# Reordering the last node phase of a graph network and moving the first gather indices of each pass

### What is the reference?

```python
h = relu(layernorm(x))
# two layers (H = 4 heads of 32):
q, k, v = h @ Wq + bq, h @ Wk + bk, h @ Wv + bv
alpha = sum(q[dst] * (k[src] + e)) / sqrt(32)          # e = edge_weight * We
w = softmax of alpha over the edges of one dst
h = segment_sum((v[src] + e) * w, dst) + h @ Ws + bs
# then
x = x + h
h = relu(layernorm(x))
summand = tensor_product(h[src], edge_attr_9, w0..w4)  # e3 irreps 32x0e + 32x1o
x = x + segment_sum(summand, dst) / sqrt(10)
```

### Which lines change?

In kind 2, the first five operations of the next batch (denominators to e part) run between aggregate and inverse of the current one; the wait for the loads (`xl`) moves from denominators to with skip. The counts of the semaphore `ch` follow. The index tile `idx` is now one tile for the whole program, and the first two groups of indices of a pass are loaded at the start of the first node phase (for pass 0) or at the end of the pass before (for passes 1 and 2).

```diff
+        idx = top.enter_context(nc.sbuf_tensor("idx", [P, 2 * RING * C], I32))
...
+        FIRST = 5 if kind == 2 else 0
...
         @block.sync
         def _(sp):
+            if kind == 0:
+                first_indices(sp, env["att"], env["idx"], env["src_p"])
...
-                act.wait_ge(ch, (2 * m + q) * per + per)
+                act.wait_ge(ch, (2 * m + q) * per + (per + FIRST))
...
+                lead = 2 if kind == 2 and n else 0
...
                 def denominators():
-                    dve.wait_ge(xl[q], (m + 1) * (16 * loads))
                     if n:
-                        after(0)
+                        after(-2 * lead)
...
                 def with_skip():
                     after(6)
+                    dve.wait_ge(xl[q], (m + 1) * (16 * loads))
...
             def batch(m, q, n, last):
                 if kind == 2:
-                    for _, step in steps(m, q, n):
+                    now = [step for _, step in steps(m, q, n)]
+                    ahead = [] if last else [step for _, step in steps(*following(m, q), min(n + 1, 2))][:FIRST]
+                    if n == 0 and not q:
+                        for step in now[:FIRST]:
+                            step()
+                    for step in now[FIRST:N_ROWS + N_STAT] + ahead:
+                        step()
+                    if last:
+                        dve.wait_ge(ch, (2 * m + q) * per + (N_ROWS + N_STAT))
+                        dve.nop(nofuse=True).then_inc(ch, FIRST)
+                    for step in now[N_ROWS + N_STAT:]:
                         step()
                     return
...
+def first_indices(sp, S, idx, src_p):
+
+    for q in range(2):
+        sp.dma_start(idx[:, q * RING * C:(q + 1) * RING * C], src_p[:, q * RING * C:(q + 1) * RING * C]).then_inc(S["idx"][q], 16)
...
-    indices(0, 0, RING)
-    indices(0, 1, RING)
     over_chunks(NT, group)
+    if L < 2:
+        first_indices(sp, S, idx, src_p)
```

More of the change, by code:

```diff
@@ L661, in denominators @@
                 def denominators():
-                    dve.wait_ge(xl[q], (m + 1) * (16 * loads))
                     if n:
-                        after(0)
+                        after(-2 * lead)
                     dve.tensor_scalar(den[:, :, :], tab(D, H), 1e-30, None, ALU.max).then_inc(ch, 1)
                 def reciprocals():
-                    after(1)
+                    after(1 - lead)
                     dve.reciprocal(rec[:, :, :], den[:, :, :]).then_inc(ch, 1)
                 def weight_sums():
-                    after(2)
+                    after(2 - lead)
                     dve.tensor_tensor(pwr[:, :, :], tab(D + H, H), rec[:, :, :], ALU.mult).then_inc(ch, 1)
@@ L679, in e_part @@
                 def e_part():
-                    after(3)
+                    after(3 - lead)
                     p4 = pwr[:, :, :].unsqueeze(3).to_broadcast((P, KB, H, CH))
@@ L685, in both @@
                 def both():
-                    after(5)
+                    after(5 - lead)
                     if kind == 1 and n:
@@ L727, in shift @@
                 def shift():
-                    after(N_ROWS + 3)
+                    after(N_ROWS + FIRST + 3)
                     dve.scalar_tensor_tensor(out=nb[:, q, :], in0=mv[:, q, :, 0], scalar=-1.0, in1=rs[:, q, :],
@@ L844, in attention_pass @@
     kv_d = env["kv_d"][L]
+    idx = env["idx"]
     name = f"e{L}_"
@@ L855, in attention_pass @@
         kv = sb("kv", [P, RING * C, 2 * D])
-        idx = sb("idx", [P, 2 * RING * C], I32)
         oh = sb("oh", [P, 2 * T, P], BF16)
```

### What did one profiled run look like?

How to read it: one execution, slowest core, us unless ns; L and a number is a source line. 1 busy time by engine, 2 the same in 40 slices (tenths; PEclk the granted TensorE clock), 3 DMA queues, 4 the chain that set the end, 5 groups by cost and what they waited for, 6 DMA issues and landing times. The chain is left out here.

```text
span 6752.2 us, 132880 instructions
## 1 busy us (share of the span) xinstructions
PE 4447.8 (66%) x26486; PEld 3313.5 (49%) x26486; DVE 5912.7 (88%) x16168; ACT 3504.4 (52%) x11229; POOL 4565.0 (68%) x4814
## 2 busy tenths in 40 slices
PE   4666666777777666666677777733556666666668
PEld 3455555655666545555566666621233333333336
DVE  4678888999999867888889999978889999999996
ACT  5333344444444223334444444446677777777775
POOL 2477777777777157777777777715777777777770
PEclk7799999999999978899999999967999999999999
DMA  5433333333333343333333333333222222222222
GB/s 204 146 107 106 107 107 107 107 107 107 107 107 106 91 132 107 107 106 107 107 106 107 107 106 107 107 99 97 60 60 60 61 60 61 61 61 61 61 59 78
DMA packets 311508, 650.66 MB, mean 96 GB/s; under 512 B 94408, under 2 KB 169687, under 8 KB 309450
## 3 DMA queue, kind: packets, MB, share of 16 engines
q0 software_dynamic: 217104, 581.09, 30.3%
q1 hardware_dynamic: 82394, 48.94, 2.5%
q10 hardware_dynamic: 11232, 12.47, 0.7%
HBM read 571.58 MB, written 70.59 MB: 95 GB/s over the span
## 5 line engine op out<-in xcount | busy, mean ns | idle before, releaser
L828 POOL DMA_INDIRECT e_kv<-kv,e_idx x3126 | 2962.1, 948 | 966.6 <-issue 902.6
L1458 PE MATMUL m_agg<-m_vals,m_oh 128*128 128x352 f32 x3708 | 1257.1, 476 | 916.6 <-DVE m_vals L1515 916.5
L828 POOL DMA_INDIRECT m_hv<-h_planar,m_idx x1563 | 1474.9, 944 | 483.6 <-issue 460.2
L991 PE MATMUL e_agg<-e_vals,e_ohf 128*128 128x136 f32 x7488 | 1234.9, 304 | 472.7 <-DVE e_vals L1146 427.2
L1458 PEld LDWEIGHTS m_agg<-m_vals,m_oh 128*128 128x128 f32 x3708 | 660.2, 191 | 1513.1 <-issue 1251.8
L991 PEld LDWEIGHTS e_agg<-e_vals,e_ohf 128*128 128x128 f32 x7488 | 1011.9, 200 | 652.2 <-ACT e_vals L1058 414.7
L1069 ACT ACTIVATE e_qw<-e_q_ps 128x12 f32<-128x12 f32 x1248 | 239.4, 192 | 2003.1 <-DVE e_prod L1129 1989.5
L981 PE MATMUL e_q_ps<-qtab,e_ohT 128*128 x7488 | 1137.2, 292 | 24.3 <-ACT e_ohT L1044 23.7
L981 PEld LDWEIGHTS e_q_ps<-qtab,e_ohT 128*128 128x128 f32 x7488 | 1021.2, 204 | 37.9 <-issue 37.0
L1129 DVE TENSOR_TENSOR e_prod<-e_kv,e_q_ps 128x384 f32<-128x384 f32 x1248 | 679.5, 544 | 340.5 <-SPq L799 288.2
L970 PE MATMUL e_ohT_ps<-ident_b,e_oh 128*128 128x128 bf16 x3744 | 444.4, 230 | 726.5 <-DVE e_oh L1114 723.7
(11 more groups left out here) (182 smaller groups left out, 5806.8 us busy)
## 6 DMA issues: line engine op xcount, KB each, us to landing
e_kv<-kv,e_idx POOLq DMA_INDIRECT x3126
kv<-n_kvs POOLq DMA_DIRECT2D x28, 896.0 KB, 4.9
m_hv<-h_planar,m_idx POOLq DMA_INDIRECT x1563
n_xin<-x_p SPq DMA_DIRECT2D x28, 448.0 KB, 4.2
skip<-n_kvs POOLq DMA_DIRECT2D x28, 448.0 KB, 5.6
n_sin<-skip SPq DMA_DIRECT2D x28, 448.0 KB, 4.9
slot_coef<-o_co SPq DMA_DIRECT2D x5, 2496.0 KB, 7.7
m_co<-slot_coef ACTq DMA_DIRECT2D x78, 156.0 KB
```

Source lines behind the costliest of these rows:

```text
L828: pool.indirect_dma_start(out=ring[:, s, :], out_offset=None, in_=table, in_offset=bass.IndirectOffsetOnAxis(ap=idx[:, q * RING * C + s:q ...
L991: last = pe.matmul(agg[:, ch % 2, 0:OW], ohf[:, ch % 2, r, :], vals[:, ch % 2, r, :], start=(r == 0), stop=(r == C - 1))
L1458: last = pe.matmul(agg[:, ch % 2, 0:MW], oh[:, ch % 2, r, :], vals[:, ch % 2, r, :], start=(r == 0), stop=(r == C - 1))
```

### How fast was the old version?

| what | value |
|---|---|
| time, median of 3 runs | 6757.03 us (6754.56 to 6761.21) |
| time of the profiled execution | 6753.87 us |
| its span | 6752.2 us |
| busy, VectorE / GpSimd / TensorE / ScalarE | 88% / 68% / 66% / 52% |
| gathers of the attention passes (L828) | x3126, mean 948 ns |
| gathers of the message pass (L828) | x1563, mean 944 ns |
| GpSimd, 4700 to 4800 us (message pass) | 75.62 us busy, 81 instructions |
| idle of GpSimd ahead of one such gather | 0.30 us, put down to "issue" |
| index issues of SyncE at a pass start, two | 0.82 us |

### Faster or slower?

Change in run time: -0.23%.

The kernel with the change took 6741.43 us (median of 10 runs, 6737.31 to 6744.09); beside it the kernel before took 6756.2 us (6752.75 to 6761.21). The ratio is 0.9977, 95% interval 0.9967 to 0.9987: 14.8 us less, and more than the spread of the runs. The profiled execution spans 6739.7 us where the one before spanned 6752.2.

A forecast was written before the change was run, and what follows sets the result against it. Gathers were taken to pace the passes, VectorE with its load and square-root waits the last node phase. Savings of 7.5 - 0.8 + 4.8 + 7.5 - 2 = 17 us gave 6740 us, range 6732 to 6748.

The forecast's parts named there:

- The covered square root: Last node phase: five operations of the next batch cover about 13 square-root holes of 0.37 us, saving 4.8 us.
- The load wait: Last node phase: moved behind the five operations, the wait for loads falls from 11.5 to 4 us, saving 7.5 us.
- the prediction's strongest rival: Last node phase: overlapping loads take 13 us, earlier gathers give nothing, about 6767 us; chances slower 0.03, within 0.2% 0.30.
- The store of x1: Last node phase: the shift comes 2.6 us later, so the residual may wait for this store, costing 2 us.
- The indices: Start of all three passes: indices loaded a phase earlier let gathers start 2.5 us sooner each, saving 7.5 us.
- The 0.8 us for the two index issues: First node phase: two index issues stand ahead of the weights on the same queue, costing 0.8 us.

### Why was the prediction right in its time, and wrong in its parts?

The main cause of the gain is that the wait for the loads of the last node phase moved from the denominators, which don't use the loaded rows, to the addition that does. With the early indices alone the kernel took 6752.4 us and the phase 163.3; with the wait moved as well, and the old order of operations, they took 6739.8 and 150.3; with the five operations ahead on top of that 6741.4 and 151.8. The kernel before took 6756. The reordering that the change is named after adds nothing that can be seen, and without the moved wait it made the kernel 41 us slower than before.

- **The time.** 6740 us was forecast, 6741.43 measured, inside the range of 6732 to 6748. The forecast for the last node phase added up to 10.3 us (4.8 for the square root, 7.5 for the loads, 2 off for the store), and the phase became 10.7 us shorter. That this agrees is luck: errors of several us in the terms cancelled.
- **The covered square root, put at 4.8 us, is the step that failed.** The prediction let five operations of the next batch run while ScalarE takes the square root, and booked the covered holes as a gain beside that of the load wait. The waits did go, from 6.5 to 0.4 us, but the two gains are not independent: the five operations now stand ahead of the shift, so that less of VectorE's work lies between a shift and the use of the buffer that it frees, 9.9 us instead of 13.4. With the old order all 6.5 us of holes stayed, no load or store was waited for, and the phase was 150.3 us against 151.8 with the change. So the reordering cost 14.5 us in new waits (5.4 for loads, 9.1 for stores) and gave some 13 back, in covered holes and in closer starts.
- **The load wait.** That a load is ready 10.76 us after the shift held: 10.8 to 11.4 us in the kernel with the change. So the prediction's strongest rival, loads of 13 us and no gain from earlier gathers, fell. The wait was to shrink from 11.5 to 4 us and shrank to 5.4. What the prediction didn't ask is what the wait would be if only its place moved: with the old order the addition came 13.4 us after the shift, later than the load, and the wait was zero.
- **The store of x1, put at 2 us, measured 9.1 us.** The residual, the addition of x that writes x1, must wait until the store of two batches earlier has emptied its buffer. The prediction named this wait but did not work it out from rows. The store lands 13.2 us after the shift; in the old order the residual came after 14.5 us and never waited, in the new one it waited in 12 of 14 batches. The store hangs on the shift only by the kernel's order: in one batch of the change x1 is finished at 4568.60 us, with the end of the residual, but GpSimd issues its store at 4580.71, behind the store of h, which waits for normalising. Issuing it first was not tried.
- **Two gains were not in the sum** and made up for this: the first denominators no longer wait for the first load (7.35 us from the start of the phase down to 4.1, a gain of 3.2 that the moved wait gives by itself), and instructions that don't wait on the one directly ahead start closer to it, 0.42 us in a batch that no load or store holds up and an estimated 4.4 us over the phase (its 10.7 us less what the waits and the start account for).
- **The indices, put at 7.5 us less 0.8.** The mechanism was that the first gather of a pass sets its end. A delay does pass through: with the first gathers held back by 41.1 us in sum, the kernel took 39.3 us longer. The size was off: the first gather starts 0.7 us after the start of a pass, not at once, so it comes 1.8 and not 2.5 us closer, 5.4 in all. With the indices early alone the kernel took 6752.4 us against 6756.4, a difference of 4.0 us that is smaller than its own interval. That an earlier start gains rests on the message pass, 2.9 to 3.1 us shorter in all four profiles with early indices; in the attention passes a gain of 1.8 us is not shown.
- **The 0.8 us for the two index issues** fits the traces. VectorE's first use of the weights comes 9.4 to 9.9 us after the start of the first node phase in the four profiles with these issues, and 9.3 and 8.6 us in the two without (the kernel before, and the one with its gathers held back): 0.7 us later on average.

What stays open is why the whole first node phase grew by more. It took 150.1 to 152.9 us in the four profiles with the issues and 149.7 and 148.6 in the two without. The kernel with the change took 152.2 us; in it TensorE was busy for 0.90 of the 4 us from 136 to 140 us, and its granted clock was 0.50 in the next 2 us, the lower of its two levels (1.2 GHz), and back at 1.00 from 144 us. In the kernel before, it was busy for 2.13 us of the same stretch and stayed at 1.00, the upper level (2.4 GHz). But the kernel with the moved wait and the old order took 151.4 us with a clock of 1.00 in 135 to 155 us, so the clock is not all of it.

### What carries over to other kernels?

Before instructions are reordered to cover a wait, put each wait at the first instruction that needs the data: that alone gave the whole gain of the phase here, 13.0 us (163.3 to 150.3). When operations are moved ahead of the point that frees a buffer, count for every transfer that hangs on that point how long after it the result is needed, in the new order as in the old; a store that is waited for two batches later counts like a load. An effect too small for the spread can be enlarged: delaying the gathers by 41 us showed that a delay passes through, 39.3 us of it. That an earlier start gains as much does not follow from it and has to be looked for in the stages, where here only one pass of three showed it.

### What did the runs show of the hardware?

In these traces the distance between two VectorE instructions goes with whether the second waits for the first. The kernel before, v part, e part, both and with skip; e part waits on nothing of v part, while both and with skip each wait on the one ahead:

```profile
4478.32 1.08 DVE L677 TENSOR_TENSOR n_t<-otab,n_rec 128x896 f32<-128x896 f32 x1
4479.32 1.08 DVE L683 TENSOR_TENSOR n_t<-n_we_o,n_pwr 128x896 f32<-128x896 f32 x1
4480.44 1.09 DVE L689 TENSOR_TENSOR n_t<-n_t 128x896 f32<-128x896 f32 x1
4481.57 1.09 DVE L698 TENSOR_TENSOR n_t<-n_t,n_sin 128x896 f32<-128x896 f32 x1
```

The kernel with the change, e part followed by inverse, and shift followed by both, where nothing waits on the one directly ahead:

```profile
4474.85 1.08 DVE L688 TENSOR_TENSOR n_t<-n_we_o,n_pwr 128x896 f32<-128x896 f32 x1
4475.86 0.19 DVE L731 RECIPROCAL n_rs<-n_sd 128x7 f32<-128x7 f32 x1
4476.08 0.17 DVE L735 SCALAR_TENSOR_TENSOR n_nb<-n_mv,n_rs 128x7 f32<-128x7 f32 x1
4476.17 1.08 DVE L694 TENSOR_TENSOR n_t<-n_t 128x896 f32<-128x896 f32 x1
```

After the e part, the next instruction starts 1.12 us later when it waits on it and 1.01 us later when it doesn't: in the second case it begins before the first has ended. Within the first group, with the same operation and the same tile size, e part follows v part after 1.00 us and both follows e part after 1.12. In an early batch of the change this shows at three places: behind aggregate the next instruction starts 0.08 us earlier than the square root accounts for, behind e part 0.12 and behind shift 0.18, which is most of the 0.42 us. Behind shift the distance grows in later batches, from 0.09 to 0.42 us, so not every batch gains so much. The Trainium skill's page "VectorE: DVE Perf Modes", section "The DRAIN you can't avoid", reports for eight copies in a row that a semaphore after each "costs nothing extra"; here the instruction that waits on the one directly ahead started 0.11 to 0.12 us later, and the measurement decides for this kernel.

A load of 24 KB that the next one waits for took 1.7 us from issue to issue on SyncE's queue (eight in 13.65 us).
